# Contexts loaded in thirds, the first layer norm and GpSimd's selection products reordered, and the first batch's keys fetched in rounds of 2, 3 and 3 head groups

## The chip, the cores and the metric

The kernel runs on the 8 cores of one Trainium2 chip. Each core works on two of the 16 batches and exchanges nothing with the others. The metric is device time in microseconds of the slowest core.

## What is computed

Two blocks follow each other. B is 16, T is 56 query rows, H is 128, the context has S = 1500 rows (`p` below), and `c` is one condition vector for each batch. Weights and biases are left out here where they only scale and shift.

```python
# block 0: one wide attention over the context, three experts, a gate
nx = layer_norm(x) * gamma + beta
w = softmax((nx @ Wq) @ (p @ Wk).T / sqrt(H))        # no heads, 56 x 1500
evidence = w @ (p @ Wv)
combined = concat([nx, evidence, c])                 # the last part is the "anchor"
probs = softmax(combined @ router_W + router_b)
h = silu(combined @ e_w1[e] + e_b1[e])               # three experts, 256 wide
routed = sum_e probs[e] * (h[e] @ e_w2[e] + e_b2[e])
g = sigmoid(silu(combined @ gate_w1 + gate_b1) @ gate_w2 + gate_b2)
x = x + g * (routed @ out_w + out_b)
# block 1: 16 heads of 8 over the same context, both sides normalised and shifted by c
xq, xkv = ada_ln(x, c), ada_ln(p, c)
q, k, v = xq @ Wq1, xkv @ Wk1, xkv @ Wv1
x = x + concat_heads(softmax(q_h @ k_h.T / sqrt(8)) @ v_h) @ Wp
```

## The kernel before

Each of the five engines has its own program, written out by hand in the order in which it runs; they meet through semaphores. TensorE is named `pe`, VectorE `dve`, ScalarE `act`, GpSimd `pool`, SyncE `sp`. In the profile they are PE, DVE, ACT, POOL and SP.

**Loads.** SyncE issues them all in one order: A (x, identity, small vectors), B (query and key weights), the two batches' contexts (112 partitions and the last 13 of each, `load_context`), then R, D, F, C, E and G with the other weights (lines 252 to 264).

**Block 0.** The first layer norm goes across four engines: centring on TensorE (L419), square on ScalarE (L747), variance on TensorE (`layer_norm_var`, L393 and L394), inverse root with three Newton steps on VectorE (`inverse_sqrt`, L905 to L912), spread over the partitions on TensorE (L399), scale and shift on VectorE (`nxT`, L978 and L980), query product (L437). VectorE first splits the seven hidden biases into three bf16 parts (L958 to L969). The context is transposed in thirds of four 125-row tiles (`transposes`, L407) into two PSUM banks that take turns (`TURNS`), and ScalarE copies each third out (L738). Then come the scores by thirds (`first_scores`, L444), their maxima on VectorE (L988), exponentials on ScalarE (L761), transposes of them (`p_transposes`, L478), and the evidence (L485). The hidden layers' products from nx (L459), from the condition (`anchors`, L464 and L465) and from the evidence (L519) add up in two banks. `keep_warm` (L414) issues products whose result nobody reads.

**Block 1's context norm.** VectorE takes statistics of each tile (`context_stats`, L923), makes the variance (`context_scales`) and three Newton steps (`step`, L944 to L948; most of these have two inputs in SBUF). GpSimd multiplies the context with the result (`norm`, L334). Beside that, GpSimd writes `identb` (L326) and six pieces of `sel` (L328), small tables of bf16 that are wanted later by the head selection (L596) and by the maxima (L633). They stand at GpSimd's start, as soon as A is there.

**Keys.** `keys` (L546) makes a third of a batch's keys. They are split into three bf16 parts: part 0 on ScalarE (L791), the rest on VectorE (L1060), part 1 on ScalarE (L796), part 2 on GpSimd or VectorE (L341, L1079). SyncE stores the parts to DRAM (`store`, L272) and fetches them back in the head layout, into `kst` (`fetch`, L280), six slots to a head group, in the rounds that `K_WINDOWS` lists; of the first round part 2 goes directly from SBUF (L298). A store waits for the part, a fetch waits for the store. TensorE takes the maxima of the scores group by group (`maxima`, L620), in order, and waits at the first group of a round for all of that round; in the first batch four warm-up products stand ahead of that wait:

```python
if c == 0 and w in [lo for lo, hi in K_WINDOWS[b]]:
    pe.wait_ge(sem(f"qblk_ready{w // HW}"), 2)
    if b == 0:
        keep_warm(4, maxima_bank(n))
    pe.wait_ge(sem(f"k_loaded{b}_{w}"), 16 * len(K_PART) + (0 if b or w else 16))
```

After that, the loop over units interleaves maxima, scores (L655), exponentials (L874) and values (L677) to the end.

## Time and profile before

| | us |
|---|---|
| three runs | 115.58, 115.94, 116.45 |
| median | 115.94 |
| the profiled execution, time | 114.11 |
| its span, slowest core (5) | 112.2 |
| spans of the eight cores | 109.5 to 112.2 |
| TensorE busy | 98.3 (88%) |
| VectorE busy | 71.5 (64%) |
| ScalarE busy | 56.9 (51%) |
| GpSimd busy | 26.2 (23%) |

The profile covers one execution. Its times count from the start of the span; the time of an execution has 1.9 us more around the span. Rows are from core 5 if nothing else is said. An instruction's start and length stand first; "x4" are four instructions in one row; what stands in brackets is the idle time of the engine ahead of it and who ended it. A transpose of float32 is one instruction of TensorE in the profile, any other float32 product is two.

### The profile page before, as it was taken

To read this page: it belongs to the slowest core of one execution; us is meant where nothing else is said; L and a number is where in the kernel's file an instruction comes from. 1 tells how busy PE (TensorE), PEld (TensorE's weight loads), DVE (VectorE), ACT (ScalarE), POOL (GpSimd) and SP (SyncE) were. 2 spreads that over 40 slices of the span, in tenths; PEclk is the share of its full clock that TensorE was granted. 3 is DMA by queue.
4 is the path that set the end of the run, shared out by engine and by line. 5 is a ranking of instruction groups with operands and counts; after the bars stand their busy time and mean duration, and the time that the engine had idled before them with its cause. 6 is when DMAs were issued, how large, how long until landed. Compare 5 with 4: busy or idle time off the path is not lost.

```text
span 112.2 us, 2643 instructions; the slowest of 8 cores (109.5 to 112.2 us)
## 1 busy us (share of the span) xinstructions
PE 98.3 (88%) x1029; PEld 67.6 (60%) x1029; DVE 71.5 (64%) x203; ACT 56.9 (51%) x122; POOL 26.2 (23%) x37
## 2 busy tenths in 40 slices
PE   5968789999999997899479999769999999989931
PEld 2535536797898676736138476446657566768631
DVE  0797978563684479638955588933899889504040
ACT  4303643420144787796615087514655776797600
POOL 8880001990004534016835000200000000000000
PEclk9999999999999999999965599976999999999985
DMA  3999995000000024558799839995000000000000
GB/s 94 220 244 202 332 408 194 19 0 0 0 0 6 0 90 169 133 176 128 211 242 285 198 42 214 243 229 124 0 6 0 0 6 0 15 1 6 0 0 10
DMA packets 5439, 11.91 MB, mean 106 GB/s; under 512 B 1157, under 2 KB 2949, under 8 KB 5428
## 3 DMA queue, kind: packets, MB, share of 16 engines
q1 hardware_dynamic: 5428, 11.75, 40.3%
q8 instruction: 8, 0.13, 0.5%
q14 instruction: 3, 0.02, 0.1%
HBM read 9.29 MB, written 2.36 MB: 104 GB/s over the span
## 4 chain that ended last, share of the span: by engine, by line
PE 49%; DMA 27%; DVE 9%; SPq 6%; ACT 3%; issue 2%; POOL 1%; DVEq 0%; ACTq 0%; POOLq 0%
DMA k_scr<-kpc 10%; PE bank L677 9%; DMA ctxn<-ctx 9%; DMA kst<-k_scr 8%; PE bank L655 7%; PE bank L620 6%; DVE mx L1110 3%; SPq L280 3%; PE bank L444 3%; PE bank L485 2%; PE bank L407 2%; PE bank L697 2%; PE bank L464 2%; SPq L252 2%; PE bank L546 2%
## 5 line engine op out<-in xcount | busy, mean ns | idle before, releaser
L1110 DVE TENSOR_REDUCE mx<-bank 112x1 f32<-112x500 f32 x48 | 30.3, 673 | 11.9 <-PE bank L620 11.8
L620 PE MATMUL bank<-kst,qblk 96*128 96x500 bf16 x48 | 18.3, 413 | 4.4 <-DMA kst<-k_scr 4.0
L655 PEld LDWEIGHTS bank<-qblk,kst 98*128 98x128 bf16 x192 | 13.8, 102 | 7.1 <-issue 1.8
L655 PE MATMUL bank<-qblk,kst 98*128 98x112 bf16 x192 | 17.7, 220 | 0.3 <-ACT P0T L874 0.2
L874 ACT ACTIVATE pd<-bank 125x448 f32<-125x448 f32 x20 | 10.5, 543 | 12.5 <-PE bank L655 12.4
L414 PE MATMUL bank<-warm 128*128 128x512 bf16 x33 | 11.4, 470 | 1.2 <-DVE warm L951 1.2
L620 PEld LDWEIGHTS bank<-kst,qblk 96*128 96x128 bf16 x48 | 4.7, 104 | 9.9 <-issue 4.2
L874 ACT ACTIVATE P0T<-bank 125x448 f32<-125x448 f32 x15 | 7.8, 542 | 3.0 <-PE bank L655 2.8
L1128 DVE RECIPROCAL rsB<-bank 128x112 f32<-128x112 f32 x4 | 3.4, 853 | 8.1 <-PE bank L688 8.1
L677 PE MATMUL bank<-pd,v 125*32 125x112 f32 x160 | 8.3, 277 | 0.0
L341 POOL TENSOR_TENSOR kpc<-ctxT,kpc 128x500 bf16<-128x500 f32 x5 | 5.7, 1132 | 7.2 <-ACT kpc L796 7.1
L414 PEld LDWEIGHTS bank<-warm 128*128 128x128 bf16 x33 | 3.7, 120 | 5.4 <-issue 2.8
L874 ACT ACTIVATE pe<-bank 125x448 f32<-125x448 f32 x9 | 4.9, 543 | 1.9 <-PE bank L655 1.9
L677 PE MATMUL bank<-P0T,v 125*32 125x112 f32 x120 | 5.7, 267 | 0.1
L334 POOL TENSOR_TENSOR hn<-ctxn,rstd 125x512 f32<-125x512 f32 x3 | 3.0, 1039 | 11.4 <-DVE rstd L948 11.4
L677 PEld LDWEIGHTS bank<-pd,v 125*32 125x32 f32 x160 | 4.9, 114 | 1.1 <-issue 0.3
L334 POOL TENSOR_TENSOR P0T<-ctxn,rstd 125x512 f32<-125x512 f32 x3 | 3.0, 1040 | 9.9 <-DVE rstd L948 9.9
L738 ACT ACTIVATE ctxT<-bank 128x500 f32<-128x500 f32 x6 | 3.4, 587 | 3.6 <-PE bank L407 3.6
L348 POOL TENSOR_TENSOR ctxT<-ctxT,kpc 128x500 f32<-128x500 f32 x3 | 3.4, 1132 | 6.8 <-ACT ctxT L851 6.8
L923 DVE BATCH_NORM_STATS2 st<-ctxn 125x6 f32<-125x128 f32 x24 | 4.9, 277 | 0.0
L791 ACT ACTIVATE kpc<-bank,kc 128x500 bf16<-128x500 f32 x6 | 4.1, 677 | 1.4 <-PE bank L546 1.4
L554 PE MATMUL bank<-wsc,P 128*125 128x128 f32 x24 | 4.3, 333 | 0.2 <-ACT v L824 0.2
(201 smaller groups left out, 189.0 us busy)
## 6 DMA issues: line engine op xcount, KB each, us to landing
kst<-k_scr SPq DMA_DIRECT2D x18, 187.5 KB, 4.9
k_scr<-kpc SPq DMA_DIRECT2D x6, 250.0 KB, 3.4
ctxn<-ctx SPq DMA_DIRECT2D x2, 672.0 KB
kst<-k_scr SPq DMA_DIRECT2D x11, 93.8 KB, 3.0
pd<-D SPq DMA_DIRECT2D x1, 963.0 KB, 10.5
k_scr<-kpc SPq DMA_DIRECT2D x6, 125.0 KB, 5.0
pe<-E SPq DMA_DIRECT2D x1, 512.0 KB, 12.5
pf<-F SPq DMA_DIRECT2D x1, 449.5 KB, 11.2
```

The lines of the kernel that those rows point to most:

```text
L334: g.tensor_tensor(hn[b][:, tiles, :], ctxn[b][:, tiles, :], rstd[b][:, tiles].unsqueeze(2).broadcast_to((KP, TPC, H)), ALU.mult).then_inc( ...
L341: g.tensor_tensor(kpc[b][:, 2, at], kr[b][:, at], kpc[b][:, 1, at], ALU.subtract).then_inc(sem(f"kpart{b}_2"), 1)
L348: g.tensor_tensor(kr[b][:, at], kr[b][:, at], kpc[b][:, 0, at], ALU.subtract).then_inc(sem("k1_rest"), 1)
L414: mm(bank[n][:, 0:512], warm[:, 0:128], warm[:, :], start=True, stop=True)
L554: last = mm(turn_bank(u)[0:KP, j * H:(j + 1) * H], hT[b][:, t * KP:(t + 1) * KP], wsc[:, b, H:2 * H], start=True, stop=True)
L620: mm(bank[maxima_bank(n)][:, 0:CH], qblk[0:SLOTS, b, w, :], kst[b][0:SLOTS, w, c * CH:(c + 1) * CH], start=True, stop=True).then_inc(sem(" ...
L655: last = mm(scB[n % 2][:, j * W2:(j + 1) * W2], kst[b][0:ROWS, w, t * KP:t * KP + FULL], qblk[0:ROWS, b, w, 0:W2], start=True, stop=True)
L677: last = mm(accO[g % 2][at:at + VW, 0:W2], v1[b][:, t, w, :], prob[n % NPROB][:, j * W2:(j + 1) * W2], start=(t == 0), stop=(t == KT - 1), ...
L791: run(kpc[b][:, 0, at], turn_bank(u)[:, 0:CH], ACT.Identity, bias=kc[:, b:b + 1]).then_inc(sem(f"kpart{b}_0"), 1)
L874: run(prob[n % NPROB], scB[n % 2][0:KP, 0:HW * W2], ACT.Exp).then_inc(sem("exp_done"), 1)
L923: chain(v.bn_stats(st[b][:, t, :], ctxn[b][:, t, :]))
L1110: v.tensor_reduce(mx[:, n // NC, n % NC:n % NC + 1], bank[maxima_bank(n)][0:W2, 0:CH], AX.X, ALU.max).then_inc(sem("a_free"), 1)
```

## The change

1. Contexts are loaded in thirds (112 partitions, four tiles of each) and one piece with the last 13 partitions. SyncE issues batch 0's behind A, with B after the first third; ScalarE issues batch 1's ahead of its first instruction.
2. TensorE transposes third by third as they come, alternating the batches, in four banks; the scores of the first third come ahead of the other transposes. Query-key weights, bias transpose and anchors 2 to 6 stand later, three warm-up products behind the evidence are gone and so are four at the start; one is new.
3. VectorE does the inverse root first and the bias parts after nxT; it copies two of the six transposed thirds. Statistics of batch 0 go between the maxima, its scales and first two steps after the exponentials' sum, the third behind e0. Statistics of batch 1 are spread further on, its scales stand behind lw, and its three steps behind qc.
4. GpSimd does `identb` and `sel` after the norm of batch 0 and the memsets.
5. Rounds of the first batch are head groups 0 and 1, 2 to 4, 5 to 7. The two direct issues of part 2 go from SyncE to ScalarE, behind its copy of the first transposed third of batch 1. ScalarE writes its half of `qblk` ahead of the copy of the second third of values.

The diff, cut to its core:

```diff
-K_WINDOWS = ((0, 2), (2, 4), (4, 8)), ((0, 4), (4, 8))
+K_WINDOWS = ((0, 2), (2, 5), (5, 8)), ((0, 4), (4, 8))
...
-TURNS = (["Wqk", "bT"] + [f"cT{b}_{c}" for b in range(B) for c in range(NC)]
+TURNS = (["cT0_0", "cT1_0", "Wqk", "cT0_2", "cT1_2", "bT"]
...
-APART = {"k0_0": 6, "k0_2": 5, "kvc": 7, "v0_0": 2, "v0_1": 3}
+APART = {"cT0_1": 5, "cT1_1": 6, "k0_0": 6, "k0_2": 5, "kvc": 7, "v0_0": 2, "v0_1": 3}
...
+            load_context(sp, 0, 0)
+            load_last(sp, 0)
...
-            load_context(0)
-            load_context(1)
+            load_context(sp, 0, 1)
+            load_context(sp, 0, 2)
...
-            sp.wait_ge(sem("kpart0_2"), NC)
-            for w in range(*first):
-                slot = K_PART.index(2)
-                sp.dma_start(kst[0][slot:SLOTS:SLOT_STEP, w, 0:S], kpc[0][16 * w:16 * w + 16, 2, :]).then_inc(sem("k_loaded0_0"), 16)
...
-            g.tensor_scalar(identb[:, :], ident[0:W2, 0:W2], 1.0, None, ALU.mult).then_inc(sem("identb_ready"), 1)
-            for slot, part in enumerate(Q_PART):
-                g.tensor_scalar(sel[:, part, :, slot:SLOTS:SLOT_STEP], ident.rearrange("p (w r) -> p w r", w=NW),
-                                1.0, None, ALU.mult).then_inc(sem("sel_ready"), 1)
...
-            pool.wait_ge(sem("loaded_ctx0"), 32)
+            def context_loaded(b):
+                pool.wait_ge(sem(f"loaded_last{b}"), 16)
+                for c in range(NC):
+                    pool.wait_ge(sem(f"loaded_ctx{b}_{c}"), 16)
+            context_loaded(0)
...
-            pool.wait_ge(sem("loaded_ctx1"), 32)
+            g.tensor_scalar(identb[:, :], ident[0:W2, 0:W2], 1.0, None, ALU.mult).then_inc(sem("identb_ready"), 1)
+            for slot, part in enumerate(Q_PART):
+                g.tensor_scalar(sel[:, part, :, slot:SLOTS:SLOT_STEP], ident.rearrange("p (w r) -> p w r", w=NW),
+                                1.0, None, ALU.mult).then_inc(sem("sel_ready"), 1)
+            context_loaded(1)
...
-            keep_warm(1)
-            pe.wait_ge(sem("loaded_B"), 16)
-            fill("Wqk", mm(turn_bank("Wqk")[:, 0:H], pb[:, B_AT["WqT"]], pb[:, B_AT["WkT"]], start=True, stop=True))
-            keep_warm(1)
+            keep_warm(2)
...
-            pe.wait_ge(sem("bias_parts_ready"), 1)
-            fill("bT", tr(turn_bank("bT")[0:3 * NF, 0:128], bias_parts[:, :, :].rearrange("p k f -> p (k f)"), ident))
-            keep_warm(4)
-            pe.wait_ge(sem("loaded_ctx0"), 32)
...
-            transposes("cT", 0, 1, ctxn[0])
+            transposes("cT", 1, 0, ctxn[1])
+            pe.wait_ge(sem("loaded_B"), 16)
+            wait_free("Wqk")
+            fill("Wqk", mm(turn_bank("Wqk")[:, 0:H], pb[:, B_AT["WqT"]], pb[:, B_AT["WkT"]], start=True, stop=True))
...
-            transposes("cT", 0, 2, ctxn[0])
...
+                pe.wait_ge(*been_read(f"cT0_{c}"))
...
-            pe.wait_ge(sem("loaded_ctx1"), 32)
-            transposes("cT", 1, 0, ctxn[1])
-            transposes("cT", 1, 1, ctxn[1])
...
+            transposes("cT", 0, 1, ctxn[0])
+            transposes("cT", 1, 1, ctxn[1])
+            keep_warm(1)
+            transposes("cT", 0, 2, ctxn[0])
...
+            pe.wait_ge(sem("bias_parts_ready"), 1)
+            wait_free("bT")
+            fill("bT", tr(turn_bank("bT")[0:3 * NF, 0:128], bias_parts[:, :, :].rearrange("p k f -> p (k f)"), ident))
...
-            anchors(2, 3)
...
-            keep_warm(2, 2)
...
-            keep_warm(1, 2)
-            anchors(4, 5)
+            anchors(2, 3)
...
-            anchors(6)
+            anchors(4, 5, 6)
...
+                if c == 0 and w % HW == 0:
+                    pe.wait_ge(sem(f"qblk_ready{w // HW}"), 2)
...
-                    pe.wait_ge(sem(f"qblk_ready{w // HW}"), 2)
...
+            load_context(act, 1, 0)
+            load_last(act, 1)
+            load_context(act, 1, 1)
+            load_context(act, 1, 2)
...
+            copy_transposes("cT", 0, 0, ctxT)
...
-            copy("bT", biasT[:, :], turn_bank("bT")[0:3 * NF, 0:128])
-            for c in range(NC):
-                copy_transposes("cT", 0, c, ctxT)
...
-            for c in range(NC):
-                copy_transposes("cT", 1, c, ctxT)
+            copy_transposes("cT", 0, 1, ctxT)
+            copy_transposes("cT", 0, 2, ctxT)
+            copy_transposes("cT", 1, 2, ctxT)
+            copy("bT", biasT[:, :], turn_bank("bT")[0:3 * NF, 0:128])
...
+            act.wait_ge(sem("kpart0_2"), NC)
+            for w in range(*K_WINDOWS[0][0]):
+                slot = K_PART.index(2)
+                act.dma_start(kst[0][slot:SLOTS:SLOT_STEP, w, 0:S], kpc[0][16 * w:16 * w + 16, 2, :]).then_inc(sem("k_loaded0_0"), 16)
...
-            copy_values(0, 1)
...
+            copy_values(0, 1)
...
+            inverse_sqrt(0)
+            v.tensor_reduce(heads[:, :], ident[:, 0:SLOTS].rearrange("p (h r) -> p h r", h=2), AX.X, ALU.add).then_inc(sem("heads_ready"), 1)
+            dve.wait_ge(sem("condTh_ready"), 1)
+            v.scalar_tensor_tensor(out=condS[:, :], in0=condTh[:, :], scalar=1.0, in1=condH[:, :], op0=ALU.add,
+                                   op1=ALU.mult).then_inc(sem("condS_ready"), 1)
+            dve.wait_ge(sem("xcg_ready"), 1)
+            dve.wait_ge(sem("rB_ready"), 1)
+            chain(v.tensor_tensor(xr[:, :], bank[4][:, 0:Q], xcg[:, :], ALU.mult))
+            chained()
+            v.tensor_scalar(nxT[:, :], xr[:, :], small["beta"], None, ALU.add).then_inc(sem("nx_ready"), 1)
+            def copy_transposes(b, c):
+                u = f"cT{b}_{c}"
+                dve.wait_ge(*full(u))
+                v.tensor_copy(ctxT[b][:, c * CH:(c + 1) * CH], turn_bank(u)[:, 0:CH]).then_inc(turn_free[turn(u)[0]], 1)
+            copy_transposes(1, 0)
...
-            inverse_sqrt(0)
-            v.tensor_reduce(heads[:, :], ident[:, 0:SLOTS].rearrange("p (h r) -> p h r", h=2), AX.X, ALU.add).then_inc(sem("heads_ready"), 1)
-            dve.wait_ge(sem("condTh_ready"), 1)
-            v.scalar_tensor_tensor(out=condS[:, :], in0=condTh[:, :], scalar=1.0, in1=condH[:, :], op0=ALU.add,
-                                   op1=ALU.mult).then_inc(sem("condS_ready"), 1)
-            dve.wait_ge(sem("xcg_ready"), 1)
-            dve.wait_ge(sem("rB_ready"), 1)
-            chain(v.tensor_tensor(xr[:, :], bank[4][:, 0:Q], xcg[:, :], ALU.mult))
-            chained()
-            v.tensor_scalar(nxT[:, :], xr[:, :], small["beta"], None, ALU.add).then_inc(sem("nx_ready"), 1)
-            dve.wait_ge(sem("loaded_ctx0"), 32)
-            context_stats(0, range(KT))
-            context_scales(0)
-            step(0, 0)
+            dve.wait_ge(sem("loaded_last0"), 16)
...
-                    step(0, 1)
+                    copy_transposes(1, 1)
+                if c < NC - 1:
+                    dve.wait_ge(sem(f"loaded_ctx0_{c}"), 16)
+                    context_stats(0, range(TPC * c, TPC * c + TPC))
...
-            step(0, NEWTON - 1)
-            dve.wait_ge(sem("loaded_ctx1"), 32)
+            c = NC - 1
+            dve.wait_ge(sem(f"loaded_ctx0_{c}"), 16)
+            context_stats(0, range(TPC * c, KT))
+            dve.wait_ge(sem("loaded_last1"), 16)
+            for c in range(NC):
+                dve.wait_ge(sem(f"loaded_ctx1_{c}"), 16)
...
-            context_stats(1, range(KT // 4, KT))
+            context_scales(0)
+            step(0, 0)
+            step(0, 1)
...
+            step(0, 2)
...
-            context_scales(1)
+            context_stats(1, range(KT // 4, 2 * TPC))
...
-            step(1, 0)
+            context_stats(1, range(2 * TPC, KT))
...
-            step(1, 1)
+            context_scales(1)
...
-            step(1, 2)
+            for k in range(NEWTON):
+                step(1, k)
...
```

What stands where, before and now, as the engines' programs have it. First GpSimd, from its memset of `sel` to batch 1's norm (P0T). Before:

```order
L323 MEMSET sel 128x2304
L326 ISA
L326 TENSOR_SCALAR identb<-pa 112x112
L328 TENSOR_SCALAR sel<-pa 128x128 x6
L334 TENSOR_TENSOR hn<-ctxn,rstd 125x512 x3
L355 MEMSET v 125x96
L356 MEMSET v 125x96x15
L355 MEMSET v 125x96
L356 MEMSET v 125x96x15
L334 TENSOR_TENSOR P0T<-ctxn,rstd 125x512 x3
```

Now:

```order
L327 MEMSET sel 128x2304
L334 ISA
L334 TENSOR_TENSOR hn<-ctxn,rstd 125x512 x3
L360 MEMSET v 125x96
L361 MEMSET v 125x96x15
L360 MEMSET v 125x96
L361 MEMSET v 125x96x15
L362 TENSOR_SCALAR identb<-pa 112x112
L364 TENSOR_SCALAR sel<-pa 128x128 x6
L334 TENSOR_TENSOR P0T<-ctxn,rstd 125x512 x3
```

The seven products from `pa` have moved from ahead of the first norm to behind the memsets.

VectorE, from the scaled key and value weights (wraw) to the hidden layers (hs). Before:

```order
L1022 TENSOR_SCALAR wraw<-pc,sck 128x256 x2
L929 TENSOR_TENSOR dm<-st 125x12
L930 SCALAR_TENSOR_TENSOR nt<-st 125x12
L932 SCALAR_TENSOR_TENSOR dm<-dm 125x12
L934 SCALAR_TENSOR_TENSOR var<-nt,dm 125x12
L936 TENSOR_SCALAR rstd<-var 125x12
L1027 TENSOR_REDUCE lmx<-bank 112x1
L944 SCALAR_TENSOR_TENSOR nt<-rstd 125x12
L946 TENSOR_TENSOR nt<-nt,var 125x12
L948 SCALAR_TENSOR_TENSOR rstd<-nt,rstd 125x12
L1030 RECIPROCAL lrec<-lsum 112x1
L1032 TENSOR_SCALAR lw<-lexp,lrec 112x3
```

Now:

```order
L1053 TENSOR_SCALAR wraw<-pc,sck 128x256 x2
L939 BN_STATS st<-ctxn 125x6 x5
L1058 TENSOR_REDUCE lmx<-bank 112x1
L939 BN_STATS st<-ctxn 125x6 x4
L1061 RECIPROCAL lrec<-lsum 112x1
L1063 TENSOR_SCALAR lw<-lexp,lrec 112x3
L945 TENSOR_TENSOR dm<-st 125x12
L946 SCALAR_TENSOR_TENSOR nt<-st 125x12
L948 SCALAR_TENSOR_TENSOR dm<-dm 125x12
L950 SCALAR_TENSOR_TENSOR var<-nt,dm 125x12
L952 TENSOR_SCALAR rstd<-var 125x12
L1068 SCALAR_TENSOR_TENSOR hs<-zt,bank 128x336
```

The scales (dm to rstd) have moved behind lw, with nine statistics ahead of them, and the Newton steps have gone from here.

TensorE, from the first layer norm's variance to the z products. Before:

```order
L394 MATMUL bank<-pa,sq 112x1
L414 MATMUL bank<-warm 128x512 x6
L429 MATMUL bank<-pa,bias_parts 21x128
L414 MATMUL bank<-warm 128x512 x4
L407 MATMUL bank<-pa,ctxn 128x125 x4
L399 MATMUL bank<-pa,ya 128x112
L407 MATMUL bank<-pa,ctxn 128x125 x4
L437 MATMUL bank<-nxT,Wqk 128x112
L407 MATMUL bank<-pa,ctxn 128x125 x12
L444 MATMUL bank<-ctxT,q0T 64x500 x2
L407 MATMUL bank<-pa,ctxn 128x125 x4
L444 MATMUL bank<-ctxT,q0T 64x500 x4
```

Now:

```order
L403 MATMUL bank<-pa,sq 112x1
L426 MATMUL bank<-warm 128x512 x6
L419 MATMUL bank<-pa,ctxn 128x125 x4
L408 MATMUL bank<-pa,ya 128x112
L419 MATMUL bank<-pa,ctxn 128x125 x4
L440 MATMUL bank<-pb 128x128
L443 MATMUL bank<-nxT,Wqk 128x112
L450 MATMUL bank<-ctxT,q0T 64x500 x2
L419 MATMUL bank<-pa,ctxn 128x125 x8
L426 MATMUL bank<-warm 128x512
L419 MATMUL bank<-pa,ctxn 128x125 x8
L450 MATMUL bank<-ctxT,q0T 64x500 x4
```

Of the 24 transposes, 8 instead of 20 stand ahead of the first scores.

## Rows read from the trace of the kernel before

**Rows 1.** The page, busy time by engine: us, share of span, instructions.

```profile
PE 98.3 (88%) x1029; PEld 67.6 (60%) x1029; DVE 71.5 (64%) x203; ACT 56.9 (51%) x122; POOL 26.2 (23%) x37
```

**Rows 2.** The chain that ended last: start us, length us, what.

```profile
3.03 9.85 DMA ctxn<-ctx
...
15.97 1.83 PE bank L444 x8
17.79 1.75 PE bank L459 x14
...
25.86 0.98 PE bank L501 x8
...
27.40 0.22 PE bank L414
...
30.36 1.66 PE bank L519 x14
...
52.91 3.88 DMA kst<-k_scr
```

**Rows 3.** Timeline of VectorE: start, length, line, instruction; in brackets idle time, releaser.

```profile
4.08 3.94 DVE L960 CAST bias_b<-pa 128x7 bf16<-128x7 f32 x1
...
8.69 0.15 DVE L905 TENSOR_SCALAR ya<-bank 112x1 int32<-112x1 int32 x1
...
13.84 0.18 DVE L929 TENSOR_TENSOR dm<-st 125x12 f32<-125x12 f32 x1
...
15.43 0.68 DVE L988 TENSOR_REDUCE mx<-bank 128x1 f32<-128x500 f32 x1
...
37.59 0.33 DVE L1068 SCALAR_TENSOR_TENSOR dl<-bank,hob,g 128x112 f32<-128x112 f32 x1 [2.50 <-PE bank L572]
...
40.29 0.22 DVE L909 SCALAR_TENSOR_TENSOR ta<-ya,ha 112x1 f32<-112x1 f32 x1
...
41.27 1.00 DVE L909 SCALAR_TENSOR_TENSOR ta<-ya,ha 112x1 f32<-112x1 f32 x1
```

**Rows 4.** Timeline of GpSimd.

```profile
4.27 3.72 POOL L328 TENSOR_SCALAR sel<-pa 128x128 bf16<-128x128 f32 x6
19.35 3.03 POOL L334 TENSOR_TENSOR hn<-ctxn,rstd 125x512 f32<-125x512 f32 x3 [11.36 <-DVE rstd L948]
...
23.84 1.35 POOL L356 MEMSET v<- 125x1440 f32 x1
...
41.12 2.38 POOL L341 TENSOR_TENSOR kpc<-ctxT,kpc 128x500 bf16<-128x500 f32 x2 [3.00 <-ACT kpc L796]
```

**Rows 5.** Timeline of TensorE.

```profile
5.79 0.41 PE L394 MATMUL bank<-pa,sq 128*112 128x1 f32 x2
...
12.92 1.07 PE L407 MATMUL bank<-pa,ctxn 125*128 125x125 f32 x8 [0.48 <-DMA ctxn<-ctx]
...
56.83 0.39 PE L620 MATMUL bank<-kst,qblk 96*128 96x500 bf16 x1 [2.34 <-DMA kst<-k_scr]
```

**Rows 6.** Stretches: length, busy time by engine, PE's clock, DMA share, GB/s.

```profile
5.00:7.00 2.00, 2.00 (x12) 1.34 (x12) 2.00 (x1) 0.28 (x1) 2.00 (x5) 1.00 1.00 273
...
57.00:60.00 3.00, 3.00 (x16) 1.56 (x16) 2.62 (x5) 1.40 (x3) 0.05 (x1) 0.53 1.03 239
```

**Rows 7.** Timeline of SyncE, DMA issues.

```profile
1.63 1.85 SPq L252 DMA_DIRECT2D ctxn<-ctx  x4
...
46.10 1.19 SPq L298 DMA_DIRECT2D kst<-kpc  x2
```

**Rows 8.** Timeline of ScalarE, its first instruction.

```profile
0.72 1.28 ACT L745 ACT_TABLE_LOAD   x1 [0.72 <-PEq L1216]
```

**Rows 9.** The page's DMA issues: count, KB each, median us from issue to landing.

```profile
pd<-D SPq DMA_DIRECT2D x1, 963.0 KB, 10.5
```

**Rows 10.** Timeline of VectorE on core 4.

```profile
3.97 0.60 DVE L960 CAST bias_b<-pa 128x7 bf16<-128x7 f32 x1
```

**Rows 11.** The same instruction on core 7, the last of the six.

```profile
4.17 3.94 DVE L960 CAST bias_b<-pa 128x7 bf16<-128x7 f32 x1
```

14 lines of the change are left out of this document (10 added, 4 removed).

## The prediction

> **What bounds the kernel now.** I read the page first, for the sum: TensorE is busy for 98.3 of 112.2 us [rows 1], so the time can only fall where TensorE waits, fills in with warm-up products, or does work behind a late input. Then the chain that ended last, in order of time: it says which input is late in each stretch. Then the timelines of VectorE, GpSimd, ScalarE and the DMA issues in those stretches, and the start on other cores.
>
> Two stretches matter. (a) The start. The chain is a context load from 3.03 to 12.88 us, and from there TensorE's own products [rows 2]. Beside it VectorE and GpSimd show something that the chain hides: the first cast of the bias parts takes 3.94 us, for 7 elements, and ends at 8.02, where the last of GpSimd's small products ends at 7.99 [rows 3, 4]. So the first layer norm, whose variance TensorE has at 6.2 us [rows 5], starts its inverse root only at 8.69. That costs little today, as contexts are later still. (b) The first batch's keys: the fetch of part 2 is issued when its store has landed, at 52.91, and lands at 56.8; TensorE waits 2.34 us for it [rows 2, 5]. Behind that wait the granted clock is 0.53, the lower of its two levels for most of the stretch [rows 6], so a wait costs more than its length.
>
> **The change, part by part.**
>
> *Front.* The bytes ahead of the last context are the same (A, B, contexts); contexts go in thirds, and ScalarE issues the second batch's. TensorE no longer needs a whole context to begin, and GpSimd's products and the bias parts leave the start. ScalarE now issues four loads first (SyncE's four took 1.85 us [rows 7]), then loads its table (1.28, over at 2.0 before [rows 8]), so it is free at 3.85, or at 5.7 if two issuers take turns; the square was wanted at about 4.4. I take 0.3 of delay between 0 and 1.3. Variance at 6.5 instead of 6.2. The inverse root was ready 1.6 us after its start at 8.69; now at 8.1. Spread, two VectorE steps, query product and its copy are some 2.3 us when nothing else holds them: first scores can start at 10.4. From there TensorE does a third of the scores (half of 1.83), 16 transposes (two times 1.07), a warm-up product (0.2), two thirds of the scores (1.83) and the bias transpose (0.1) [rows 2, 5]: over at 15.6, against 17.79, **-2.2**. The next gate is D, landed at 4.8 + 10.5 = 15.3 [rows 9], behind the same bytes. Bounds: if the last third lands as late as now, 12.9, then transposes, a copy and scores give 12.9 + 1.1 + 0.6 + 0.9 = 15.5, so that alone costs nothing; if pieces of 2 KB move so slowly that thirds and D come 2 us later, the gain is nil.
>
> *Filler and order behind it.* From z's first product to the one behind the router TensorE now takes 30.36 - 17.79 = 12.57 us, with three warm-up products of 0.22 in it [rows 2]. They go; the anchors only move, two of them (0.9) from ahead of the evidence to behind it. The third exponential, which these two covered, comes before z and two anchors end, as the maximum is earlier too. **-0.6.** The end of the evidence, E, thus moves from 25.86 to 22.8.
>
> *VectorE's new order.* Scales and one Newton step take 1.6 us (13.84 to 15.43 [rows 3]), with a second step 2.2; the 2.8 us of evidence products hide them. The third step, behind e0 and ahead of eT, is hidden by the 1 us of the ss products. If that cover were gone, each would come onto the path in full. GpSimd's norms start at E + 1.1, where TensorE wants the first at E + 8.
>
> *GpSimd beside VectorE* is the part that can turn the sign. Norms and memsets took 19.35 to 25.2, the six products of `sel` 3.72 us, and identb ahead of them some 0.5 more [rows 4]. In the new order norms run from E + 1.1 to E + 4.1, memsets to E + 6.9, products to E + 11.1. VectorE does the scaled weights at E + 1.85, beside the norms; batch 1's scales at about E + 6.1 to E + 7.0; and its nine Newton instructions from E + 8.9, beside the products. The rows say that such instructions wait for GpSimd: the cast, and the step of 1.00 us beside a GpSimd product from 41.12, which takes 0.22 otherwise [rows 3, 4]. On core 4 the cast took 0.60, getting in between two products; on cores 0, 1, 2, 3, 5 and 7 it was held to the last [rows 3, 10, 11]. Cheap end: VectorE gets in after one product, and everything is done by the time dl may start (37.59, so E + 12): 0. Middle: Newton steps held to E + 11.1, then 1.7 us, so x1 comes 0.9 late. Dear end: the first rival. I take **+0.5**, between the first two: the Newton steps begin well inside the products, the scales ahead of them.
>
> A rule of the Trainium skill speaks against the change here. "SBUF — State Buffer", section "Who interferes with whom", lets a VectorE instruction with two SBUF inputs contend with any GpSimd instruction that reads SBUF, and the second to issue is blocked fully. The trace agrees: 1.00 us instead of 0.22.
>
> *Keys.* Two issues (1.19 us [rows 7]) leave SyncE for ScalarE, so it comes to part 2's store up to 1.2 us sooner; none of it, if the fetch of part 1 ahead of it then waits for its own store. I take 0.7. The second round has 3 head groups instead of 2: half as many bytes more in the same queue, up to 1.5 us if bytes set its landing, nothing if the 3.9 us from issue to landing do; I take 0.5. Against it, a shorter wait and the last round, wanted three products later, give back some of the slow stretch, 0 to 1, taken as 0.5. ScalarE pays 1.2 us ahead of value copies with 1 us and more to spare: the warm-up products ahead of head group 0 cover it. Together between -2.2 and +1.5, taken as **-0.7**.
>
> *Sum:* -2.2 - 0.6 + 0.5 - 0.7 = **-3.0** us. The profiled execution took 114.11 us (span 112.2 and 1.9 around it), the runs' median is 115.94: 1.6% apart. The difference comes off both: 111.1 for an execution like the profiled one, by the median **113.0**.
>
> **Rivals.**
> - *VectorE is caught by the small products (slower).* If the scaled weights are held through all three norms, to E + 4.1 instead of by one of them, then the statistics, lmx and lw behind them come late, and batch 1's scales start at E + 6.7 and run into the products from E + 6.9, which hold them to E + 11.1. Behind them in VectorE's order stand hs and hw: hw ends at E + 13.5, where TensorE wants it at E + 9.4. That is +4.1, and the lower clock behind a wait that long some +1.5 more. With the other terms, -3.5: 118.0, between 116 and 119.5. It decides by some 0.3 us of slack. For it: the six cores. Against it: norms lie end to end, one per 1.01 us, and VectorE did get in between two products of GpSimd at 42.3 (the step of 1.00 ended there, the second product of the pair began after it).
> - *The front gives nothing.* The DMA engines' share is 1.00 from 5 to 7 us, at 273 GB/s [rows 6]; smaller pieces move slower, last third and D come 2 us later, and the filler and the keys are left: 115.2. Against it: TensorE waits only 0.48 us for whole contexts at 12.92 [rows 5]. A second issuer brings no second set of engines. The Trainium skill's "DMA: Bandwidth & Descriptors", section "Issuing engines are not separate DMA queues", has a second issuer save issue time only; no row of before can show it.
> - *The bigger second round lands late*, by the full 1.5 us, and the slow stretch stays: 114.5.
>
> **How the numbers follow.** Forecast 0.52 (its own range 111.2 to 114.6), VectorE caught 0.23, front gives nothing 0.15, late round 0.10. About 1% can be told from no change: 114.8 and 117.1. Faster: 0.49 of the forecast, 0.06 of the late round, 0.03 of the second rival: 0.58. Slower: 0.17 of the first rival, 0.03 of the second: 0.20. Same: 0.22. Range 110.8 to 117.6: the low end is the forecast with the cheap ends of GpSimd (-0.5) and of keys (-1.5) and a little of D's 0.3; the high end leaves out somewhat over half of the first rival.
>
> **What would show it.** The inverse root of the first norm near 6.5, first scores near 10.4, z from 15.3 to 16, no cast of 4 us at the start. E near 22.8. Scaled weights in under 1.3 us together, no VectorE instruction between them and hs longer than 0.6; one long Newton instruction, x1 within 1 us of its place behind E. The wait at head group 2 under 2.3 us. Wrong if TensorE waits for hs or hw, if D or a context releases it after 16.5, or if the clock falls between 30 and 45 us.

## The result, and the profile after

| | before | changed |
|---|---|---|
| median, us | 116.19 (115.58 to 118.02, 4 runs) | 118.91 (118.03 to 121.34, 4 runs) |
| ratio of undisturbed executions | | 1.030, 95% interval 1.020 to 1.041 |
| profiled execution, time / span of slowest core | 114.11 / 112.2 | 118.08 / 116.1 (core 6) |
| spans of the eight cores, mean | 111.2 | 113.1 |
| x1T on VectorE starts, mean of the cores | 38.1 | 42.4 |
| from x1T to the end, mean of the cores | 73.1 | 70.6 |

The change makes the kernel 2.7 us slower by the medians, where 3.0 us less was forecast. In some executions the cores of one die are behind those of the other at a lower clock, or the whole is over 1.5% above the fastest; medians take in all executions, ratios, and further down the mean spans if nothing else is said, only the undisturbed ones. The last two rows say where the time goes: 4.3 us are lost before x1T, block 0's output, and 2.4 us are won behind it. Of the 2.4 the keys part by itself gives only some (experiments 4 and 5).

Rows of the changed kernel are from core 6. First its start: VectorE's first instruction on A, ScalarE's own issues and its table load, and TensorE's filler, first scores and first layer of z (start us, length us, engine, line, instruction, and in brackets the idle time and who ended it).

```profile
4.92 0.15 DVE L969 TENSOR_SCALAR hgb<-pa 128x1 f32<-128x1 f32 x1 [3.81 <-DMA pa<-A]
```
```profile
0.72 0.41 ACTq L252 DMA_DIRECT2D ctxn<-ctx  x1
...
2.68 1.28 ACT L757 ACT_TABLE_LOAD   x1 [2.68 <-issue]
4.92 0.20 ACT L757 ACTIVATE condTh<-pa 128x2 f32<-128x2 f32 x1 [0.96 <-DMA pa<-A]
```
```profile
6.99 2.72 PE L426 MATMUL bank<-warm 128*128 128x512 bf16 x6
...
12.93 1.06 PE L450 MATMUL bank<-ctxT,q0T 128*64 128x500 f32 x4 [0.42 <-ACT q0T L765]
...
18.00 1.71 PE L469 MATMUL bank<-nxT,pd 128*128 128x112 f32 x14
```

The 4 us cast of [rows 3] is gone, but A lands at 4.9, and ScalarE, ready at 3.96, waits for it too. First scores start at 12.93 (predicted 10.4), z at 18.00 (15.6; 17.79 in [rows 2]). Over the cores z starts at 17.7 on average, against 17.9 before: the front gave 0.2 us.

Then the stretch between E, the end of the evidence (24.98 here), and x1T. VectorE, GpSimd and TensorE. The last fence has stretches: their length, the busy time of TensorE, its weight loads, VectorE, ScalarE and GpSimd (instructions in brackets), then TensorE's granted clock, DMA share and GB/s.

```profile
26.87 1.48 DVE L1053 TENSOR_SCALAR wraw<-pc,sck 128x256 f32<-128x256 f32 x2
...
31.07 1.00 DVE L1063 TENSOR_SCALAR lw<-lexp,lrec 112x3 f32<-112x3 f32 x1
31.20 0.86 DVE L945 TENSOR_TENSOR dm<-st 125x12 f32<-125x12 f32 x1
...
32.63 3.62 DVE L952 TENSOR_SCALAR rstd<-var 125x12 int32<-125x12 int32 x1
32.73 3.52 DVE L1068 SCALAR_TENSOR_TENSOR hs<-zt,bank 128x336 f32<-128x336 f32 x2
...
44.06 0.28 DVE L1102 TENSOR_TENSOR x1T<-dl,pa 128x112 f32<-128x112 f32 x1
```
```profile
26.11 3.13 POOL L334 TENSOR_TENSOR hn<-ctxn,rstd 125x512 f32<-125x512 f32 x3 [22.87 <-DVE rstd L964]
...
30.70 1.33 POOL L361 MEMSET v<- 125x1440 f32 x1
32.02 0.50 POOL L362 TENSOR_SCALAR identb<-pa 112x112 bf16<-112x112 f32 x1
32.50 3.72 POOL L364 TENSOR_SCALAR sel<-pa 128x128 bf16<-128x128 f32 x6
```
```profile
29.85 2.67 PE L526 MATMUL bank<-evT,pd 128*128 128x112 f32 x14
...
36.42 0.45 PE L568 MATMUL bank<-hs,pe 128*128 128x112 f32 x2 [1.78 <-DVE hs L1068]
...
38.58 2.90 PE L575 MATMUL bank<-zt,pe 128*128 128x112 f32 x12
```
```profile
24.00:30.00 6.00, 6.00 (x53) 4.96 (x50) 4.77 (x21) 0.26 (x1) 3.89 (x5) 1.00 0.00 0
30.00:34.00 4.00, 4.00 (x23) 4.00 (x23) 3.79 (x14) 1.35 (x4) 4.00 (x7) 0.57 0.00 0
34.00:38.00 4.00, 2.22 (x15) 1.63 (x14) 3.81 (x11) 1.00 (x4) 2.22 (x4) 0.92 0.01 4
38.00:44.00 6.00, 6.00 (x22) 4.81 (x23) 1.62 (x9) 1.52 (x3) 3.03 (x3) 0.50 0.00 0
```

The same places in the kernel before, core 5:

```profile
29.37 0.17 DVE L936 TENSOR_SCALAR rstd<-var 125x12 int32<-125x12 int32 x1
...
31.18 0.23 DVE L1032 TENSOR_SCALAR lw<-lexp,lrec 112x3 f32<-112x3 f32 x1
```
```profile
30.00:34.00 4.00, 4.00 (x35) 3.90 (x35) 3.11 (x14) 1.93 (x6) 0.00 (x0) 1.00 0.02 4
...
38.00:44.00 6.00, 5.16 (x32) 3.61 (x30) 4.64 (x13) 4.92 (x14) 2.39 (x3) 1.00 0.29 107
```

Three things are to be seen. First, the last of batch 1's scales (rstd, L952; 0.17 us before) stands beside all six `sel` products and ends with them, at 36.2; hs is queued behind it and TensorE waits 1.78 us for it. That hold, 3.2 to 3.6 us, is there on all eight cores; four of them (0, 1, 6 and 7) show the wait of 1.78, the other four, whose clock fell sooner behind E (at 3.3 to 3.5 us instead of 4.8 to 5.6), one of 0.33 to 0.38. Second, the clock is at its lower level for much of 30 to 34 us, ahead of that wait and while TensorE shows no idle time: L526 takes 2.67 us, 1.79 in the same view of the kernel before (1.66 in the chain of [rows 2]). Third, it is at 0.50 again from 38 to 44 behind the wait: L575 takes 2.90 us, 1.59 on the core of [rows 5]. From E to x1T are 19.1 to 19.5 us on those four cores and 16.2 on the others, against 12.1 on every core before. lw (0.23 us before) took 1.00 here, beside a memset; it is held so on the same four cores, and takes 0.26 to 0.37 on the others, where it comes behind the memsets.

Last, the keys: the wait at head group 2 and at the second batch.

```profile
62.24 0.39 PE L628 MATMUL bank<-kst,qblk 96*128 96x500 bf16 x1 [1.49 <-DVE nm_parts L1153]
...
77.96 0.37 PE L628 MATMUL bank<-kst,qblk 96*128 96x500 bf16 x1 [3.03 <-DMA kst<-k_scr]
```

The wait at head group 2 is 1.49 us (2.34 in [rows 5]); the row names VectorE, but TensorE's weight load at the same place was released by the DMA. The clock stays 1.00 from 58 to 78, where [rows 6] show 0.53 from 57 to 60. That is the best of the cores: over all eight it is 0.91 to 1.00 from 58 to 78, against 0.77 to 0.92 before. The wait at the second batch has grown, to 3.03 us from 1.66.

### The profile page after: what moved, and what is told of

Its sections match the earlier page's. It is cut to its first block, busy times and chain, and to the rows that moved or that the text cites. A ratio compares the mean times of both kernels' runs of the same rounds, so it can differ in the third digit from the quotient of the medians.

```text
span 116.1 us, 2648 instructions; the slowest of 8 cores (109.8 to 116.1 us)
## 1 busy us (share of the span) xinstructions
PE 100.2 (86%) x1023; PEld 69.8 (60%) x1023; DVE 72.8 (63%) x205; ACT 55.7 (48%) x120; POOL 26.2 (23%) x37
## 4 chain that ended last, share of the span: by engine, by line
PE 53%; DVE 14%; DMA 13%; SPq 13%; issue 3%; ACT 2%; DVEq 0%; ACTq 0%
SPq L288 11%; PE bank L685 9%; PE bank L663 6%; DMA k_scr<-kpc 6%; PE bank L628 5%; PE bank L419 4%; DMA kst<-k_scr 4%; DMA pa<-A 4%; DVE mx L1142 3%; PE bank L426 3%; DVE rstd L952 3%; PE bank L450 3%; PE bank L575 2%; PE bank L495 2%; PE bank L553 2%
## 5 line engine op out<-in xcount | busy, mean ns | idle before, releaser
L628 PE MATMUL bank<-kst,qblk 96*128 96x500 bf16 x48 | 17.0, 385 | 4.8 <-DMA kst<-k_scr 3.0
L663 PE MATMUL bank<-qblk,kst 98*128 98x112 bf16 x192 | 17.1, 215 | 0.3 <-ACT P0T L890 0.2
L663 PEld LDWEIGHTS bank<-qblk,kst 98*128 98x128 bf16 x192 | 13.2, 99 | 6.5 <-issue 0.8
L426 PE MATMUL bank<-warm 128*128 128x512 bf16 x27 | 10.0, 509 | 1.3 <-DVE warm L967 1.2
L426 PEld LDWEIGHTS bank<-warm 128*128 128x128 bf16 x27 | 3.1, 126 | 5.8 <-issue 3.2
L746 ACT ACTIVATE ctxT<-bank 128x500 f32<-128x500 f32 x4 | 2.2, 586 | 6.4 <-PE bank L419 6.4
L836 ACT ACTIVATE v<-bank 125x512 f32<-125x512 f32 x6 | 3.6, 598 | 1.8 <-issue 1.3
L685 PE MATMUL bank<-pe,v 125*32 125x112 f32 x72 | 4.2, 279 | 0.0
```

Source lines behind the costliest of these rows:

```text
L426: mm(bank[n][:, 0:512], warm[:, 0:128], warm[:, :], start=True, stop=True)
L628: mm(bank[maxima_bank(n)][:, 0:CH], qblk[0:SLOTS, b, w, :], kst[b][0:SLOTS, w, c * CH:(c + 1) * CH], start=True, stop=True).then_inc(sem(" ...
L663: last = mm(scB[n % 2][:, j * W2:(j + 1) * W2], kst[b][0:ROWS, w, t * KP:t * KP + FULL], qblk[0:ROWS, b, w, 0:W2], start=True, stop=True)
L685: last = mm(accO[g % 2][at:at + VW, 0:W2], v1[b][:, t, w, :], prob[n % NPROB][:, j * W2:(j + 1) * W2], start=(t == 0), stop=(t == KT - 1), ...
L836: run(v1[b][:, TPC * c:TPC * c + TPC, :, 0:16], turn_bank(u)[0:KP, 0:TPC * H].rearrange("p (t w x) -> p t w x", t=TPC, w=NW), ACT.Copy).th ...
```

## The experiments

The time is that of the slowest of eight cores, and each core's clock falls at other moments in every execution, so the median of few executions scatters; beside it stand the mean span over the cores (in brackets the number of undisturbed executions in it; the expectations quote it over all) and the mean start of x1T in the profiled execution. The kernel before was timed again each time and has 111.2 to 111.9 as mean span. A mean span of one or two executions is a weak number.

| version | median | mean span | x1T |
|---|---|---|---|
| before | 116.1 to 116.7 | 111.2 to 111.9 | 38.1 |
| changed | 118.91 | 113.9 (3) | 42.4 |
| changed, repeated | 119.57 | 114.0 (2) | 43.1 |
| changed, small products early | 116.20 | 110.7 (3) | 38.9 |
| changed, scales behind qc | 118.70 | 111.2 (3) | 40.3 |
| changed, filler and order back | 122.78 | 117.4 (3) | 45.4 |
| small products early, filler back | 120.56 | 112.3 (1) | none |
| small products early, filler and order back | 117.11 | 110.8 (2) | 40.1 |
| small products early, contexts on SyncE | 117.30 | 111.4 (3) | 40.8 |
| the same and three filler products back | 116.45 | 110.5 (1) | 39.7 |
| combination | 116.71 | 110.3 (1) | 39.1 |
| combination, contexts on SyncE | 114.22 | 109.3 (4) | 36.5 |
| before, small products late | 117.18 | 111.7 (6) | 38.5 |
| before, no filler, new order | 119.25 | 113.8 (1) | 41.4 |
| before, keys part | 115.80 | 109.1 (1) | 38.9 |
| before, rounds only | 115.29 | 110.1 (2) | 39.4 |

**1. The small products moved away.** In GpSimd's program of the changed kernel, with the same four lines taken out behind the memsets:

```diff
+            pool.wait_ge(sem("bias_parts_ready"), 1)
+            g.tensor_scalar(identb[:, :], ident[0:W2, 0:W2], 1.0, None, ALU.mult).then_inc(sem("identb_ready"), 1)
+            for slot, part in enumerate(Q_PART):
+                g.tensor_scalar(sel[:, part, :, slot:SLOTS:SLOT_STEP], ident.rearrange("p (w r) -> p w r", w=NW),
+                                1.0, None, ALU.mult).then_inc(sem("sel_ready"), 1)
             context_loaded(0)
```

> Changed kernel with identb and the six sel products moved from behind the memsets to ahead of the first batch's norm, behind a wait for the bias parts (13 us on core 6). There VectorE has only maxima, a copy out of PSUM and statistics. Theory (the products hold batch 1's scales, and hs and hw behind them): z still starts at 18.0, the VectorE instruction at the head of rstd takes 0.2 instead of 3.6, TensorE does not wait for hs, x1T is 3.5 to 5.5 us earlier; 113.5 us. Rival (the loss is the low clock from 30 us on, set by the new order of TensorE's work, and VectorE's hold only lies beside it): x1T moves by under 2 us, 116.5 us.

Ratio to before 0.999, interval 0.990 to 1.007; mean span 3.2 us below the changed kernel. rstd takes 0.17 us on all cores, TensorE waits for hs on none, x1T comes at 38.9. So the hold is a cause, worth about 3 us: without it the changed kernel is as fast as the one before. But 113.5 did not come. The second thing stayed (start, length and clock on core 5; at the full clock L527 takes 1.79 us):

```profile
29.57 3.11 PE L527 MATMUL bank<-evT,pd 128*128 128x112 f32 x14
```
```profile
30.00:34.00 4.00, 4.00 (x25) 4.00 (x24) 3.38 (x14) 1.29 (x4) 1.75 (x3) 0.60 0.00 0
```

**2. The scales moved instead.** `context_scales(1)` goes from behind lw to behind qc; the products stay late.

> Changed kernel with batch 1's scales moved on VectorE from behind lw to behind qc; GpSimd is as changed, so its products still run from 32.5 to 36.2 us. Theory (only what stands behind the scales in VectorE's order is hurt): hs and hw come on time, the hold moves to the scales behind qc or is gone, scales and three steps (2.6 us) end near 38.9 us and x1T comes about 1 us later than with the products moved away: 114.5 us. Rival (the products slow every VectorE instruction beside them, hs and hw too): no gain, 118.

hs and hw (both are `hs` in the rows, the first 336 wide, the second 448) read PSUM as their second input. hw takes its usual 0.62 us beside the products on all eight cores, hs its 0.50 on the two where it falls there (1 and 7). The scales themselves are not held either: on six cores the first of them run in 0.16 to 0.29 us beside the last products, though they have two inputs in SBUF. What is late in the changed kernel is late because it stands behind a held instruction. On core 6:

```profile
32.69 0.62 DVE L1067 SCALAR_TENSOR_TENSOR hs<-zt,bank 128x448 f32<-128x448 f32 x1 [1.30 <-ACT zt L790]
...
34.44 0.29 DVE L945 TENSOR_TENSOR dm<-st 125x12 f32<-125x12 f32 x1
...
38.22 0.49 DVE L1102 TENSOR_TENSOR x1T<-dl,pa 128x112 f32<-128x112 f32 x1
```
```profile
31.52 3.72 POOL L364 TENSOR_SCALAR sel<-pa 128x128 bf16<-128x128 f32 x6
```

The mean span fell by 2.7 us, but the median hardly (118.70; ratio 1.025, interval 1.020 to 1.031): on three cores (1, 3 and 7) the clock fell earlier or longer and x1T came at 42; on two of them (1 and 7) A had also landed 1.1 us later than in the mean of the changed kernel, at 6.2. The time expected, 114.5, was a miss.

**3. The small products late in the kernel before.** Only the move of identb and sel behind the memsets.

> Kernel before with only identb and sel moved behind the memsets (25.2 to 29.4 us). The start is free of them, so the cast of the bias parts takes 0.2 and not 3.9 us, the last of the held instructions is now wraw at 28.1, for 1.3 us at most, with hs 2 us behind. Theory (place, not lateness, is what costs): TensorE waits for neither hs nor hw, 115 to 116.5 us, no difference that can be told. Rival (products beside VectorE's busy stretch cost wherever they stand): 2 us or more slower than before.

Ratio 1.007, interval 1.002 to 1.012: 1.2% at most to lose. Core 5:

```profile
25.72 4.23 POOL L355 TENSOR_SCALAR sel<-pa 128x128 bf16<-128x128 f32 x6
```
```profile
28.19 1.30 DVE L1022 TENSOR_SCALAR wraw<-pc,sck 128x256 f32<-128x256 f32 x2
```

Here wraw is held, until about 29.5, and has 2 us of slack. It is not held to the end of the products: VectorE gets in, and the six take 4.23 us instead of 3.72. The move costs little in this order of VectorE and 3 us in the changed one.

**4. and 5. The keys part alone, and the rounds alone** (in the second the direct issues stay on SyncE).

```diff
-K_WINDOWS = ((0, 2), (2, 4), (4, 8)), ((0, 4), (4, 8))
+K_WINDOWS = ((0, 2), (2, 5), (5, 8)), ((0, 4), (4, 8))
```

> Kernel before with only the keys part of the change: first batch's rounds of 2, 3 and 3 head groups, the two direct issues of part 2 on ScalarE, the copy of values behind qblk. Prediction's term: 0.7 us faster, bounds -2.2 and +1.5. From the changed kernel's trace (21.2 us from the first maxima to the second batch's, 23.6 before, but 1 us more from x1 to the first maxima) I expect 1.0 to 1.5 us faster, 114.6. Rival: the shorter stretch came from what was late ahead of it, and this alone gives nothing, 116.

> Kernel before with the rounds of 2, 3 and 3 head groups, but the direct issues of part 2 left on SyncE. With both the mean core span was 110.4 against 111.7 of the kernel before. Theory (SyncE's 1.2 us of issues ahead of the fetch of part 1 and the store of part 2 are what the move takes off the path): the wait at head group 2 longer by 0.7 to 1.2 us than with the issues on ScalarE, mean core span about 111.2. Rival (the rounds do it all): mean core span 110.4 again.

Over all runs the mean span is 110.4 for the part and 110.7 for the rounds, against 111.7 and 111.6: -1.3 and -0.9. The rounds do most of it; 0.4 us for the issues on ScalarE is within what the runs scatter. The wait at head group 2 is not what fell: 1.09 us on core 5, but 0.9 to 2.9 over the cores, against 1.1 to 2.9 before. What is gone is the wait for the third round: 0.3 to 2.8 us at head group 4 on three cores of the kernel before, none at head group 5 on any core of the two versions. As a mean of the eight cores that is 0.6 us of the 0.9; where the rest comes from was not traced. The 0.8 us of mean span expected of the issues did not come.

**6. The filler and the order of the anchors, on top of 1.**

```diff
             p_transposes(1)
+            anchors(2, 3)
             p_transposes(2)
...
+            keep_warm(2, 2)
             pe.wait_ge(sem("e0_ready"), 1)
             tr(et, e0[:, :], ident).then_inc(sem("et_full"), 1)
-            anchors(2, 3)
+            keep_warm(1, 2)
+            anchors(4, 5)
```

> The version with the small products moved away (116.2 us, mean core span 111.1), with the three warm-up products behind the evidence put back and nothing else. The profiles of the changed kernel and of the two versions made from it show a granted clock of 0.5 to 0.85 between 28 and 36 us on every core, the kernel before 1.00 there on every core. Theory (the missing filler lets the clock fall): the clock stays 1.00 from 24 to 36, the products of z from the evidence take 1.8 instead of 3.1 us, x1T comes 0.8 to 1.3 us earlier although 0.6 us of products are added; 115.2 us. Rival (what counts is that anchors 2 and 3 no longer stand between the transposes of the exponentials): the clock falls as before, x1T 0.6 us later, 116.8.

> As the version with the three warm-up products put back, and anchors 2 and 3 between the transposes of the exponentials again, so that TensorE's order from the second layer of z to the router is that of the kernel before. Theory (missing filler alone): same time as with the warm-up products only, 115.2 us, clock 1.00 in both. Rival (the order of the anchors): only this one keeps the clock at 1.00 from 24 to 36 us; 115.2 here and 116.8 there.

The version with only the three products back is inconclusive. Its profiled execution ran at the lower clock almost throughout and took 171 us. The other three took 119.5 to 120.6 with mean spans of 112.1 to 113.0, above the 111.1 without the products: the 115.2 us of the theory did not come, and no trace shows why. With products and order back the clock is 1.00 from 24 to 52 us on six cores, and falls on the two where it had already fallen at 4 to 16 us; x1T comes at 38.0 to 39.6 on the six, at 43 and 44 on the two. The mean span did not move (110.8 against 110.7): E comes 1.1 us later, with filler and anchors ahead of it again, which spends what the clock gives, and lw is still held beside the memset (0.92 us on all eight cores).

**7. Filler out, anchors moved, in the kernel before.** The reverse of 6, nothing else: the term of the prediction by itself. It does not part the filler from the anchors.

> Kernel before with only TensorE's order behind z as in the changed kernel: three warm-up products gone, anchors 2 and 3 behind the transpose of e0, 4 to 6 behind the evidence's product. Prediction's term: 0.6 us faster. Theory from the later profiles: the clock falls at about 29 us on most cores to the lower level for 4 to 6 us, the products of z from the evidence take 3.1 instead of 1.8 us, x1T comes 0.5 to 1.5 us later than before: 117. Rival (the fall comes from the new front, not from the missing products): clock 1.00 there, x1T 0.6 us earlier, 115.6.

119.25 against 116.30 us. The clock falls on all eight cores between 28 and 36 us, while TensorE has no idle time. Core 3, TensorE and the clock, and below it the same stretch of the kernel before:

```profile
29.66 2.85 PE L516 MATMUL bank<-evT,pd 128*128 128x112 f32 x14
```
```profile
28.00:34.00 6.00, 6.00 (x38) 5.74 (x37) 2.73 (x13) 1.35 (x4) 0.00 (x0) 0.72 0.01 3
```
```profile
28.00:34.00 6.00, 6.00 (x50) 5.46 (x49) 4.54 (x25) 1.81 (x6) 0.00 (x0) 1.00 0.00 0
```

The theory held, at more than its price: 2.2 us of mean span (1.8 over all executions), and x1T 3.2 us later, since on half of the cores the clock stayed low until about 42.

**8. The fourth combination: filler and order back, small products late.** The changed kernel has neither the filler nor the small products early, experiment 1 has only the small products early, experiment 6 has both, and this one has only filler and order.

> The changed kernel with only TensorE's order and the three warm-up products behind the evidence as before; GpSimd's small products stay late, between lw and hs. Theory (two causes that share one price: either brings the clock down between 28 and 44 us, and the hold of VectorE alone makes TensorE wait for hs): clock 1.00 until the wait for hs, the hold of rstd still 3 us or more, TensorE waits 2 us or more for hs, the clock falls behind that wait, x1T 41 to 44 us, time 117.5 to 119. Rival (the missing filler is the cause, the hold only shows where TensorE is slow anyway): x1T near 39.5, as with the products moved, 116.5 to 117.

> The changed kernel itself, unedited, in the same call: 118.5 to 119.5 us, mean core span near 113.9, first scores, holds and clock as in its first profile on most cores.

The repeat agrees with the first timing: 119.57 us, with the hold on seven cores; on core 1 rstd, beside the same products, took 0.52 us, and TensorE did not wait for hs. The fourth combination is the slowest version of all, 122.78 us, ratio 1.056, interval 1.049 to 1.063. Core 5, VectorE, TensorE and the clock:

```profile
33.53 3.62 DVE L955 TENSOR_SCALAR rstd<-var 125x12 int32<-125x12 int32 x1
```
```profile
37.32 0.74 PE L571 MATMUL bank<-hs,pe 128*128 128x112 f32 x2 [2.69 <-DVE hs L1071]
```
```profile
28.00:34.00 6.00, 4.90 (x39) 4.36 (x38) 5.82 (x21) 1.51 (x5) 6.00 (x9) 1.00 0.00 0
34.00:38.00 4.00, 1.31 (x9) 1.14 (x9) 3.88 (x5) 0.25 (x1) 3.12 (x6) 0.81 0.00 0
38.00:44.00 6.00, 6.00 (x23) 4.70 (x23) 2.15 (x14) 1.59 (x4) 3.03 (x3) 0.50 0.01 3
```

With the clock held up, TensorE comes to lw and hs sooner and waits longer (1.1 and 2.69 us on seven cores), and there the clock falls, for 7 to 10 us; on core 7 it had fallen at 31 and stayed low for 14. So hold and filler are not a sum: the hold costs 3.2 us of mean span without filler and 6.6 with it. Read the other way, filler and old order cost the changed kernel 3.5 us (117.4 against 113.9), change nothing with the hold gone (110.8 against 110.7), and are worth 2.2 us in the kernel before. The theory had the mechanism and missed the size by 4 us.

**9. A on time.** The four issues of batch 1's contexts go from ScalarE to SyncE, on top of 1; then with the three filler products.

```diff
-            load_context(act, 1, 0)
-            load_last(act, 1)
-            load_context(act, 1, 1)
-            load_context(act, 1, 2)
...
+            load_context(sp, 1, 0)
+            load_last(sp, 1)
             load_context(sp, 0, 1)
+            load_context(sp, 1, 1)
             load_context(sp, 0, 2)
+            load_context(sp, 1, 2)
```

> The version with the small products moved away, with all contexts issued by SyncE (A, first thirds and last rows of both batches with B between, then the other thirds), none by ScalarE. Theory (loads issued by ScalarE beside SyncE's make A late and fill the queues ahead of it): A lands at 3.3 to 3.8 us instead of 4.5 to 5.1, the inverse root starts at 6.0 instead of 7.2, and z starts 0.5 to 1.3 us earlier; 115.5 us. Rival (A is late because more bytes are asked for before it is there, whoever asks; SyncE has issued two thirds of them by then): A still at 4.5 or later, 116.2 us. Against a gain: with four more issues ahead of it SyncE issues D later by 1 us.

> The version with all contexts issued by SyncE and the small products moved, with only the three warm-up products behind the evidence put back, anchors as changed. Without them every core had its clock at 0.50 to 0.85 between 28 and 38 us. Theory (the three products hold the clock): 1.00 from 24 to 40 on most cores, x1T 37 to 38 instead of 38 to 41.9 us, 114.5. Rival (anchors 2 and 3 between the transposes of the exponentials hold it, or the fall is set further ahead): clock falls as before, 117 or more.

Without filler A lands at 3.3 to 4.1 us (mean 3.7) against 4.3 to 5.6 (5.1) in the changed kernel, and on core 5 the predicted front appears:

```profile
3.74 0.15 DVE L970 TENSOR_SCALAR hgb<-pa 128x1 f32<-128x1 f32 x1 [2.62 <-DMA pa<-A]
```
```profile
10.31 1.06 PE L455 MATMUL bank<-ctxT,q0T 128*64 128x500 f32 x4 [0.42 <-ACT q0T L766]
...
15.38 1.71 PE L474 MATMUL bank<-nxT,pd 128*128 128x112 f32 x14
```

On average first scores start at 10.9 and z at 16.2, 1.3 us earlier than with only the small products moved. None of it reached the end: without filler the clock is below 1.00 for 6 to 14 us between 24 and 41 on every core, and x1T is at 40.8 instead of 38.9. With the three products back, and nothing else, the products of z from the evidence take 1.79 us on seven cores, where they took 2.3 to 3.3 on all eight without: here the three products alone keep the clock up to that point. Behind it neither theory came: from 24 to 40 the clock held on cores 0, 2 and 7 only, as another hold appeared on six cores (0, 1 and 3 to 6). On four of these the clock is low behind it, and on core 5 it had fallen at 28. Core 3, VectorE, GpSimd, TensorE:

```profile
24.75 4.89 DVE L1056 TENSOR_SCALAR wraw<-pc,sck 128x256 f32<-128x256 f32 x2
```
```profile
23.61 3.08 POOL L338 TENSOR_TENSOR hn<-ctxn,rstd 125x512 f32<-125x512 f32 x3 [8.76 <-DVE rstd L967]
...
28.15 1.34 POOL L370 MEMSET v<- 125x1440 f32 x1
```
```profile
31.83 0.92 PE L539 MATMUL bank<-pa,lw 112*128 112x112 f32 x6 [2.08 <-DVE lw L1066]
```

wraw is held until GpSimd's whole run of norms and memsets is over, and lw and TensorE with it; on cores 2 and 7, where it starts as long behind the first norm (1.15 us against 1.14), it took 2.08 us.

**10. The combination.** The small products and the four memsets ahead of batch 0's norm, the scales behind qc, filler and order as before; first with ScalarE's issues, then with all contexts on SyncE.

> All at once: small products and the four memsets ahead of the first batch's norm, batch 1's scales behind qc, TensorE's order behind z as in the kernel before with its warm-up products. Compared with the version with only the small products moved: lw takes 0.2 instead of 1.0 us beside no memset (-0.8), hs no longer has the scales ahead of it (0 to -1), clock 1.00 from 24 to 36 (-1.3), filler +0.6. x1T near 36.8 instead of 38.9 us, 114.0 us. If the clock falls anyway or another wait takes the place, 116.

> The combination (small products and memsets early on GpSimd, batch 1's scales behind qc, TensorE's order and warm-up products behind the evidence as before), with all contexts issued by SyncE. With contexts on SyncE A landed at 3.3 to 4.1 us and the evidence ended on average 1.3 us earlier than with ScalarE's issues. Theory (front worth 2 us once A is on time, filler keeps the clock): evidence ends near 23.5 + 0.5, x1T at 36.5 to 37.5 us, clock 1.00 from 24 to 36 on most cores, 112.5 to 113.5 us, faster than both. Rival (a front with less waiting lets the clock fall between 24 and 40, as with contexts on SyncE and no filler, where every core had 6 to 11 us at the lower level): 115.5 or more.

The first does not reach its 114.0 us in the median; A lands at 4.4 to 5.9. The second takes 114.22 us, ratio to before 0.983, interval 0.974 to 0.992, 4% below the changed kernel: faster than both, though a little above the range given. Several things are changed at once in it, so it prices none of them. First scores start at 10.4 on average and z at 15.7. On core 5 no instruction of VectorE behind wraw is held, the clock is 1.00 from 24 to 52 on every core, and x1T comes at 36.45 (mean 36.5):

```profile
28.07 1.79 PE L534 MATMUL bank<-evT,pd 128*128 128x112 f32 x14
```
```profile
30.00:34.00 4.00, 3.73 (x29) 3.37 (x30) 3.58 (x16) 2.00 (x5) 0.00 (x0) 1.00 0.01 4
```

## Why the prediction was wrong

- *GpSimd beside VectorE, +0.5.* This is the step that failed: the hold costs 3.2 us (experiment 1). "The scales ahead of them" did not come true. The first rival did: scales at E + 6.2 on core 6 (given as 6.7), caught until E + 11.2 (11.1), hs behind them. Its way there was another. wraw was not held through all three norms, it ended at E + 3.4; on four cores lw, held beside the memset, ate 0.8 us of slack, which no row of before shows, and on the other four the low clock brought the router's product, and lw with it, 0.8 us later. With the memsets gone from there (experiment 10) lw takes 0.23 us on all eight cores. What was caught was not what the prediction named, either: beside the products the two-input scales take 0.16 to 0.29 us (experiment 2), and the one-input rstd takes 3.6.
- *The rival's number* (118.0 us, 116 to 119.5) is close to 118.9 partly by luck. It has 5.6 us for the hold and the lower clock behind it, which cost 3.2, and credits 2.2 to a front that gave 0.2.
- *Filler and order, -0.6.* On the four cores whose clock fell late behind E the work shrank as worked out (z's first product to the products behind the router: 11.85 us, from 12.50 in the same view); on the other four it is 12.8 to 12.9. What failed is the unsaid price of the clock: the warm-up products were costed at their length, and "they go" at a gain. Taken out of the kernel before, together with the move of the anchors, they cost 2.2 us. It isn't shown that this makes the changed kernel slower than the one before, since putting both back there gave nothing or cost more (experiment 8). The clock was looked at behind a wait only [rows 6]; it also falls where TensorE is never idle.
- *Front, -2.2.* Gave 0.2. The failed step is "I take 0.3 of delay between 0 and 1.3": the delay was 1.5 on average, and not by ScalarE being busy, which was free at 3.96, but by A itself. On five cores the six warm-up products behind the variance also took 2.4 to 2.7 us instead of 1.46, which no run explains. With A on time first scores and z started at 10.31 and 15.38 on core 5, near the predicted 10.4 and 15.6, and on average at 10.4 and 15.7 in the last version of experiment 10, so pieces of 2 KB and D were no limit, and the second rival (the front gives nothing) was right on the outcome and wrong on the cause. The Trainium skill's "DMA: Bandwidth & Descriptors", section "Issuing engines are not separate DMA queues", has the DMAs of all issuing engines interleave on the same 16 engines; the trace agrees as far as that A, issued at 0.73 beside ScalarE's first at 0.72, lands 1.4 us later when both issue (5.1 on average, 3.7 when SyncE issues all).
- *Keys, -0.7.* Right in sign, a little small: -1.3 for the whole part alone and -0.9 for the rounds alone, inside -2.2 and +1.5. Credited to the wrong part: not the earlier store, but mostly a third round for which TensorE no longer waits. The third rival (late round) did not come; the wait at head group 2 was 0.3 to 2.7 us over the cores.
- *The sum.* 118.9 lies above the range of 110.8 to 117.6, which left out over half of the first rival. As an estimate, the hold (3.2 for 0.5) and the front (0.2 for 2.2) are 4.7 of the 5.9 us between 113.0 and 118.9. The rest is not assigned: filler and order have no one price, as the hold is dearer behind a full clock than behind a low one.

## What to carry to other kernels

A GpSimd run of short instructions end to end can be one long instruction for a VectorE instruction that contends with it. It isn't always, so allow for both: look at what stands behind the first instruction that can be caught, and put such runs where VectorE only reads PSUM or takes statistics. Never cost a warm-up product at its length alone, even between instructions with no idle time; take it out alone, look at the granted clock behind it, and do so in the kernel where it will be missing, as filler and order were worth 2.2 us in the kernel before and cost 3.5 us in the changed one. And do not let a second engine issue bulk loads beside the one small load on which everything waits.
